# Attention scores by pairs of heads, each head on its own 64 rows of the array

**Trace summary.** The page is one execution under the profiler, slowest core; times in us unless marked ns, Lnnn a source line. Parts: engine busy times, 40 slices in busy tenths (PEclk is TensorE's granted clock), DMA queues, the critical chain, the costliest instruction groups (busy, mean ns, idle before and its releaser), DMA issues.

```text
span 4275.4 us, 81554 instructions
## 1 busy us (share of the span) xinstructions
PE 4117.0 (96%) x27603; PEld 2510.2 (59%) x27603; DVE 2786.4 (65%) x4762; ACT 2046.6 (48%) x3423; POOL 407.8 (10%) x192
## 2 busy tenths in 40 slices
PE   3999999999999999999999999999999999999998
PEld 1555655656656665656555666565656556656665
DVE  4766666666657666676666667666666666667665
ACT  0245454554545445454544555455454444545444
POOL 3010001000100010010000100010010001000100
PEclk6799999999999999999999999999999999999999
DMA  3212332133223322322232223212422232223222
GB/s 92 53 36 44 78 51 54 36 72 62 39 59 62 61 42 51 76 41 53 57 59 53 41 65 66 54 36 59 74 39 54 46 67 56 39 68 61 53 42 46
DMA packets 134189, 234.72 MB, mean 55 GB/s; under 512 B 45700, under 2 KB 86684, under 8 KB 133724
## 3 DMA queue, kind: packets, MB, share of 16 engines
q1 hardware_dynamic: 114320, 226.43, 26.8%
q10 hardware_dynamic: 19404, 2.41, 0.5%
HBM read 23.95 MB, written 14.14 MB: 9 GB/s over the span
## 4 chain that ended last, share of the span: by engine, by line
PE 90%; DVE 5%; DMA 2%; issue 1%; ACT 1%; SPq 0%; POOL 0%; ACTq 0%; DVEq 0%; POOLq 0%
PE ps_s L855 32%; PE ps_m L831 19%; PE ps_u L866 18%; PE ps_m L823 9%; PE ps_m L789 4%; DVE mx L608 3%; PE ps_m L885 2%; PE ps_m L798 2%; DMA rsum<-rec_b 1%; PE ps_m L838 1%; PE ps_m L871 1%; DVE rel_b L603 1%; PE ps_m L754 1%; ACT rel_a L459 1%; PE ps_m L778 1%
## 5 line engine op out<-in xcount | busy, mean ns | idle before, releaser
L498 ACT ACTIVATE probs<-ps_s 128x512 f32<-128x512 f32 x3072 | 1793.1, 598 | 1611.8 <-PE ps_s L855 1035.4
L608 DVE TENSOR_REDUCE mx<-ps_m 128x1 f32<-128x512 f32 x3136 | 2043.8, 685 | 312.9 <-PE ps_m L831 300.8
L831 PE MATMUL ps_m<-kk,qa 128*128 128x512 f32 x3136 | 1350.2, 444 | 26.0 <-DVE rel_b L603 19.9
L855 PE MATMUL ps_s<-qa,kk 128*128 128x512 f32 x3072 | 1281.5, 417 | 19.0 <-issue 18.8
L855 PE MATMUL ps_s<-qb,kk 128*128 128x512 f32 x3072 | 1225.3, 399 | 0.0
L831 PEld LDWEIGHTS ps_m<-kk,qa 128*128 128x128 f32 x3136 | 593.2, 193 | 692.5 <-issue 434.4
L866 PE MATMUL ps_u<-probs,vv 128*32 128x512 f32 x6176 | 839.3, 616 | 26.7 <-DVE att L704 26.2
L855 PEld LDWEIGHTS ps_s<-qa,kk 128*128 128x128 f32 x3072 | 589.4, 192 | 211.6 <-issue 84.8
L855 PEld LDWEIGHTS ps_s<-qb,kk 128*128 128x128 f32 x3072 | 589.5, 192 | 108.8
L603 DVE TENSOR_TENSOR rel_b<-ps_m,rel_a 128x512 fp32r<-128x512 f32 x200 | 183.2, 917 | 519.5 <-ACT rel_a L459 519.5
L823 PE MATMUL ps_m<-qx,tab 128*128 128x32 bf16 x9600 | 426.9, 205 | 31.5 <-POOL qx L416 31.2
(11 more groups left out here) (85 smaller groups left out, 1229.3 us busy)
## 6 DMA issues: line engine op xcount, KB each, us to landing
qa<-rel_a SPq DMA_DIRECT2D x392, 128.0 KB, 3.1
qb<-rel_b SPq DMA_DIRECT2D x98, 512.0 KB, 12.7
qa<-qk_a SPq DMA_DIRECT2D x392, 64.0 KB, 2.6
qb<-qk_b SPq DMA_DIRECT2D x98, 256.0 KB, 6.7
out_x<-xtok SPq DMA_DIRECT2D x17, 768.0 KB, 3.9
kk<-qk_a SPq DMA_DIRECT2D x196, 64.0 KB, 2.5
kk<-qk_b SPq DMA_DIRECT2D x196, 64.0 KB, 2.6
xtok<-out_x SPq DMA_DIRECT2D x9, 768.0 KB, 4.9
```

Source lines behind the costliest of these rows:

```text
L498: nc.scalar.activation(probs[:, unit % RING, HALF * step:HALF * step + HALF], ps_s[n % BANKS][:], ACT.Exp).then_inc(exp_done, 1)
L608: nc.vector.tensor_reduce(mx[:, j, n // 2, n % 2:n % 2 + 1], bank[no % BANKS][:], AX.X, ALU.max).then_inc(free[no % BANKS], 1)
L831: nc.tensor.matmul(dst[:], qa[p][:, j, P * (n // 2):P * (n // 2) + P], kk[p][:, j, HALF * (n % 2):HALF * (n % 2) + HALF], start=True, stop ...
L855: last = nc.tensor.matmul(ps_s[n % BANKS][:], kk[p][:, j, P * c:P * c + P], stack[:, j, cols], start=m == 0, stop=m == 1)
```

**Old kernel.**

| what | before |
|---|---|
| median of 3 runs | 4278.44 us (4268.58 to 4289.18) |
| the profiled execution: its own time | 4277.18 us |
| its span in the trace | 4275.4 us |
| mean granted TensorE clock | 0.965 |
| TensorE (PE) busy | 4117.0 us, 96% |
| VectorE (DVE) busy | 2786.4 us, 65% |
| ScalarE (ACT) busy | 2046.6 us, 48% |
| GpSimd (POOL) busy | 407.8 us, 10% |
| DMA moved | 234.72 MB, mean 55 GB/s |

**Reference program.**

```python
x = x + attention(group_norm(x))          # twice, with weights L0 and L1

attn = q * scale @ k.T                     # 1024 x 1024 for each head
attn = attn + rel_h[..., :, None] + rel_w[..., None, :]   # rel = q . table, per key row and key column
attn = softmax(attn)
out = (attn @ v) @ proj_w + proj_b
```

**Change tried.** The four heads of a group become two pairs. One head of a pair has partitions 0 to 63 of every stack, the other 64 to 127, so each matmul of a score covers 64 rows, and a score half takes three of them (`ka` with `qa`, `kb` with `qb`, `kc` with `qc`) where it took two over 128 rows. A unit is now one chunk of keys, one half of the queries and both heads of a pair: three matmuls for the first head, then three for the second. The order of units is half by half, where it was head by head with both halves. A piece for the maxima is two matmuls, one for each head, into two of the three banks. The wait ahead of a unit's scores covers both of its banks. The stacks are filled by 38 transfers a group (28 before), for the group after the next one, at the end of a group. The copy of the output sums out of PSUM is made in two halves. The core of the diff:

```diff
+SLOTS = 2 * RING
+PAIRS = HPG // 2
+TILE = 64
...
+    rest = pair_pieces()
+    room = {u: 2.1 - sum(DVE_US[kind] for step in at[u] for kind, _ in step) - EXTRA_US.get(u, 0)
+            for u in range(FIRST_MAX, LAST_MAX + 1)}
+    every, due, total = len(rest) / sum(room.values()), 0, len(rest)
+    for u in range(FIRST_MAX, LAST_MAX + 1):
+        for step in (1, 2):
+            due += room[u] * every / 2
+            while rest and total - len(rest) < due - 0.2:
+                at[u][step].append(rest.pop(0))
+                if rest and rest[0] == ("max", (1, 3)):
+                    at[u][step].append(("turn", 0))
+    at[LAST_MAX][2] += rest
+    at[LAST_MAX + 1][1].insert(0, ("turn", 1))
...
+        qa = [sb(f"qa{p}", [P, PAIRS, 2, T], F32R) for p in range(2)]
+        qb = [sb(f"qb{p}", [P, PAIRS, T], F32R) for p in range(2)]
+        qc = [sb(f"qc{p}", [P, PAIRS, T], F32R) for p in range(2)]
+        ka = [sb(f"ka{p}", [P, PAIRS, T], F32R) for p in range(2)]
+        kb = [sb(f"kb{p}", [P, PAIRS, T], F32R) for p in range(2)]
+        kc = sb("kc", [P, T], F32R)
...
+                for jj in range(PAIRS):
+                    for t in range(2):
+                        j, r = 2 * jj + t, TILE * t
+                        q_head = qk_a[j:GC:HPG, :].rearrange("c (a t) -> c a t", a=1).to_broadcast([HD, 2, T])
+                        w_head = rel_a[0][j:P:HPG, :].rearrange("k (a t) -> k a t", a=1).to_broadcast([W, 2, T])
+                        for dst, src in ((qa[p][r:r + HD, jj], q_head), (ka[p][r:r + HD, jj], qk_a[GC + j:P:HPG, :]),
+                                         (qa[p][r + HD:r + 48, jj], w_head),
+                                         (qa[p][r + 48:r + TILE, jj, 0], rel_a[1][j:GC:HPG, :]),
+                                         (qa[p][r + 48:r + TILE, jj, 1], rel_a[1][GC + j:P:HPG, :])):
+                            sp.dma_start(dst.bitcast(F32), src).then_inc(a_placed[jj], 16)
                 sp.wait_ge(qkb_ready, done + 1)
-                for j in range(HPG):
-                    head(j)
-                q = slice(0, GC)
-                rel = [slice(r, r + 32) for r in RELROW]
-                for dst, src in ((qb[p][0:HD], qk_b[q, :]), (qb[p][HD:2 * HD], qk_b[q, :]),
-                                 (qb[p][rel[0]], rel_b[0][:]), (qb[p][rel[1]], rel_b[1][:])):
-                    sp.dma_start(dst.bitcast(F32), src).then_inc(b_placed, 16)
-
-            def place_max(j, p, turn_no, i):
+                for piece in range(9):
+                    for t in range(2):
+                        r, q, k = TILE * t, slice(t, GC, 2), slice(GC + t, P, 2)
+                        dst, src = ((qb[p][r:r + 16], qk_a[q, :]), (qb[p][r + 16:r + 32], qk_b[q, :]), (qb[p][r + 32:r + 48], qk_b[q, :]),
+                                    (kb[p][r:r + 16], qk_b[k, :]), (kb[p][r + 16:r + 32], qk_a[k, :]), (kb[p][r + 32:r + 48], qk_b[k, :]),
+                                    (qc[p][r:r + 32], rel_b[0][t:P:2, :]),
+                                    (qb[p][r + 48:r + 64], rel_b[1][t:GC:2, :]),
+                                    (qc[p][r + 32:r + 48], rel_b[1][GC + t:P:2, :]))[piece]
+                        sp.dma_start(dst.bitcast(F32), src).then_inc(b_placed, 16)
...
+                        if step == 0:
+                            for n in (2 * unit, 2 * unit + 1):
+                                act.wait_ge(scores_ready, i * (GPR * UNITS * 2) + n + 1)
+                                if n >= HPG:
+                                    act.wait_ge(pv_done, i * (GPR * CHUNKS * 2) + n // HPG)
+                                nc.scalar.activation(slot(n), ps_s[n % BANKS][:], ACT.Exp).then_inc(exp_done, 1)
...
+            def row_max(jj, n, no, i):
+                for t in range(2):
+                    written(dve, no + t, i)
+                    at = CHUNKS * t + n // 2
+                    nc.vector.tensor_reduce(mx[:, jj, at, n % 2:n % 2 + 1], bank[(no + t) % BANKS][:], AX.X,
+                                            ALU.max).then_inc(free[(no + t) % BANKS], 1)
...
-            def scores_for_max(arg, p, group, no, i):
-                j, n = arg
+            def scores_for_max(jj, n, p, group, no, i):
+
                 if n == 0:
-                    pe.wait_ge(ak_placed[j], 16 * N_AK * (group + 1))
-                dst = bank_for(no, i)
-                nc.tensor.matmul(dst[:], qa[p][:, j, P * (n // 2):P * (n // 2) + P], kk[p][:, j, HALF * (n % 2):HALF * (n % 2) + HALF],
-                                 start=True, stop=True).then_inc(full[no % BANKS], 1)
-
-            def turn_max(j, group, no, i):
-                pe.wait_ge(max_ready, HPG * group + j + 1)
+                    pe.wait_ge(a_placed[jj], 16 * N_A * (group + 1))
+                dst = [bank_for(no + t, i) for t in range(2)]
+                for t in range(2):
+                    rows = tile_rows(t)
+                    nc.tensor.matmul(dst[t][:], qa[p][rows, jj, n % 2, P * (n // 2):P * (n // 2) + P],
+                                     ka[p][rows, jj, HALF * (n % 2):HALF * (n % 2) + HALF],
+                                     start=True, stop=True).then_inc(full[(no + t) % BANKS], 1)
...
-            def scores(s, u, half, group, i):
-
-                c, j, p = u // HPG, u % HPG, s % 2
-                n = 2 * (s * UNITS + u) + half
-                if u == 0 and half == 0:
+            def scores(s, u, group, i):
+
+                half, c, jj, p = u // (2 * CHUNKS), u % (2 * CHUNKS) // 2, u % 2, s % 2
+                n = 2 * (s * UNITS + u)
+                if u == 0:
                     pe.wait_ge(b_placed, 16 * N_B * (group + 1))
-                if c == 0 and half == 0:
-                    pe.wait_ge(max_placed[j], 16 * (group + 1))
-                exps(i * (2 * GPR * UNITS) + n + 1 - BANKS)
-                cols = slice(HALF * half, HALF * half + HALF)
-                for m, stack in enumerate((qa[p], qb[p])):
-                    last = nc.tensor.matmul(ps_s[n % BANKS][:], kk[p][:, j, P * c:P * c + P], stack[:, j, cols],
-                                            start=m == 0, stop=m == 1)
-                last.then_inc(scores_ready, 1)
-
-            def pv(s, c, half, first, last_chunk):
+                if u < 2:
+                    pe.wait_ge(max_placed[jj], 32 * (group + 1))
+                exps(i * (2 * GPR * UNITS) + n + 2 - BANKS)
+                cols, keys = slice(HALF * half, HALF * half + HALF), slice(P * c, P * c + P)
+                for t in range(2):
+                    rows = tile_rows(t)
+                    for m, (k, q) in enumerate(((ka[p][:, jj, keys], qa[p][:, jj, c // (CHUNKS // 2), cols]),
+                                                (kb[p][:, jj, keys], qb[p][:, jj, cols]), (kc[:, keys], qc[p][:, jj, cols]))):
+                        one = nc.tensor.matmul(ps_s[(n + t) % BANKS][:], k[rows], q[rows], start=m == 0, stop=m == 2)
+                        if m == 2:
+                            one.then_inc(scores_ready, 1)
+
+            def pv(s, half, c, first, last_chunk):
 
                 p = s % 2
                 cols = slice(HALF * half, HALF * half + HALF)
                 for j in range(HPG):
                     r = slice(HROWS * j, HROWS * j + HROWS)
-                    slot = (s * UNITS + c * HPG + j) % RING
-                    last = nc.tensor.matmul(ps_u[r, cols], vv[p][:, c, r], probs[:, slot, cols], start=first, stop=last_chunk)
+                    n = 2 * (s * UNITS + half * 2 * CHUNKS + 2 * c) + j
+                    last = nc.tensor.matmul(ps_u[r, cols], vv[p][:, c, r], slot(n), start=first, stop=last_chunk)
```

More of the change, by code:

```diff
@@ L49, with pair_pieces, width @@
 GN_EPS = 1e-5
[L50 to L60, removed]
-    for j in range(HPG):
[L62 to L66, removed]
+MAXROW = 48
+MARKS = 2 * PAIRS * 3 + 1
+N_A = 10
+N_B = 18
+def pair_pieces():
+    return [("max", (jj, n)) for jj in range(PAIRS) for n in range(2 * CHUNKS)]
+def width(piece):
+    return 2 if piece[0] == "max" else 1
 def round_pieces(s):
@@ L78, in round_pieces @@
         places.update({(10, 1): ("gn", 0), (13, 1): ("gn", 1)})
-    places[0, 1] = ("turn", HPG - 1)
     for (u, step), piece in places.items():
         at[u][step].append(piece)
[L83 to L93, removed]
+    rest = pair_pieces()
[11 more added lines that the diff above has]
+    at[LAST_MAX + 1][1].insert(0, ("turn", 1))
     return at
-MAX_UNIT = 4
+FIRST_MAX, LAST_MAX = 4, 29
 SUMS_AT, REC_AT = (4, 0), (8, 0)
+COPY_AT = (2, 18)
+RECIPROCALS_AT = 6
 V_AT = {(1, 2): ("v", 0), (3, 1): ("vt", 0)}
-QK_AT = {(17, 0): ("qk", 0), (18, 0): ("qk", 1), (21, 2): ("q2", 0),
-         (24, 0): ("rel", 0), (26, 0): ("rel", 1), (28, 0): ("rel", 2), (30, 0): ("rel", 3)}
-SHARE = {"qk": 0, "v": 1, "q2": 0, "vt": 0, "rel": -1, "turn": 0, "norm": 0, "proj": 0, "xt": -1, "gn": -1}
+QK_AT = {(18, 0): ("qk", 0), (19, 0): ("qk", 1), (22, 2): ("q2", 0),
```

(115 more changed lines are left out.)

69 lines of the change are left out of this document (29 added, 40 removed).

**Outcome.** The kernel now needs 28.0% more time.

The changed kernel takes 5465.26 us (5449.97 to 5495.72) against 4273.51 us for the kernel before on the same chip: the ratio is 1.280, with a 95% interval of 1.272 to 1.287. The profiled execution took 5449.97 us, with a span of 5448.1 us.

What follows compares the result with a forecast made beforehand. TensorE was taken to bound the kernel, at 90% of the chain. Overlap saving 3.7 us a group, against 4 us for exponentials and 1 us for maxima, gave +1.3 us a group, about 60 us: 4335 us, range 4110 to 4600.

Steps and rivals of the forecast that it cites:

- the sum: Per group: 3.7 us less in matmul slots, 4 us more for exponentials, 1 us more for maxima; net +1.3 us, about 60 us.
- Three and three lets only one of six matmuls run beside another: Score matmuls of a pair, started in order: only the second head's first joins the first head's third; four slots a unit.
- The forecast saving of 3.7 us a group: TensorE's matmul slots: 176 a group, 40.5 us, where the kernel before has 192, 44.2 us; 177 us less in all.
- The prediction's case of full overlap, 4110 us: Strongest way to a faster kernel: overlap is full and new waits hide behind VectorE's old ones; faster had 0.35.
- the new waits: TensorE waiting for the previous unit's first exponential, 4 us a group, and for two of three maxima banks, 1 us a group.
- its tails: TensorE: a tail added ahead of each of the 16 values steps, within the forecast's 176 slots a group.
- For the exponentials the prediction had 4 us a group: Scores wait for the previous unit's first exponential: 0.25 us for each of 16 units without a values step.
- For the maxima, two of three banks at once, it had 1 us a group: Maxima pieces need two of three banks at once, which VectorE takes 2 x 0.685 us to empty: 1 us a group.

**Why the prediction was wrong.**

The prediction was 4335 us (4110 to 4600) and the kernel took 5465 us. Slower was forecast, with a chance of 0.53 and a price of about 60 us, but the larger part of the loss came from a term that the sum did not hold, so that the direction says little for the argument.

**The main cause is a queue of transfers, which the sum did not contain.** The prediction counted matmul slots and waits for ScalarE and VectorE, and gave no price to the fill of the stacks, though the change takes it from 28 to 38 transfers and adds 1.3 MB a group. That is the step that failed. The two small transfers with the reciprocals of the softmax sums are sent when some 30 of the 38 have been issued. The fill's pieces of 16 or 32 rows of SBUF drain at 120 GB/s with the DMA engines full; the first piece of the reciprocals starts 9.6 us after its issue and the last ends 20.9 us after, at the median (1.2 and 2.5 us before). In one group of the trace the matmul that needs them ran 23 us after the issue. TensorE waited 690 us for them in all (24 us before), 14.4 us a group, and ran on at half its clock after each of the long waits: the clock was at its lower level for 1619 us, where it was 301 us before.

With the last 18 of the 38 transfers issued only after the reciprocals had landed, and the matmuls as they were, the changed kernel took 4698 us, 767 us less. With 12 more transfers of this kind (1.0 MB) in the kernel before, its `qb` transfers moved ahead of half of the heads, and no matmul changed, it took 5047 us, 778 us more. Adding 1.3 MB to the kernel before behind the reciprocals, or 4.2 MB of copies to HBM ahead of them, cost nothing (4269 and 4276 us): it is not the bytes, but what is still standing in the queues when a small urgent transfer joins them. What holds the first piece back for 9.6 us, the making of the fill's pieces or the DMA engines themselves, was not told apart.

The Trainium skill, "DMA: Bandwidth & Descriptors" (Issuing engines are not separate DMA queues), says that transfers started by ScalarE and by SyncE run on the same 16 DMA engines and interleave; the trace agrees: ScalarE's 16 KB took 20.9 us behind SyncE's fill, its pieces going between those of the fill. The Trainium skill, "SBUF — State Buffer" (Door 1), ties the speed of a transfer to how many of 16 ports its partitions reach; 16 neighbouring rows reach four, which by the page's 436 GB/s for all sixteen is an estimate of 109 GB/s. The 120 GB/s of the fill, a mix of 16 and 32 rows, and the 370 GB/s of copies of 128 rows would fit this, but no run shows it: the copies went to HBM and the fill to SBUF, and the number of rows was not varied by itself.

**"Three and three lets only one of six matmuls run beside another" was wrong, and in the kernel's favour.** Four slots of 0.23 us were forecast for a pair; it takes three, with both heads starting together, and the same in either order (4698 and 4696 us). The forecast saving of 3.7 us a group was too small: by count, the 128 score slots of a group become 96 and the 64 for the maxima become 32, which is 64 slots of 0.23 us, or 14.7 us a group. The prediction's case of full overlap, 4110 us, was mispriced as well. It is about the forecast's own four slots a unit without the new waits (177 us less); three slots a unit, with its tails kept, would be 48 slots less a group, about 530 us, and some 3750 us. The Trainium skill, "TensorE: Matmul & The Clock Gate" (Part 3, The mechanism), says that matmuls start and end strictly in program order. The trace of the changed kernel does not agree: the second head's first matmul starts at 2510.63, with the first head's first and ahead of its second at 2510.85, though it stands fourth in the program. The measurement decides.

**The new waits were seen, and one was mis-sized.** For the exponentials the prediction had 4 us a group, 192 us in all; measured were 131 us. For the maxima, two of three banks at once, it had 1 us a group, 48 us; measured were 327 us. With the score slots gone TensorE comes to the banks sooner than VectorE, at 2 x 0.685 us a pair, can empty them. In the changed kernel with the last 18 transfers later, where this wait was 317 us, reductions of half the columns (and the queries scaled down, so that the exponentials stay finite) cut it to 204 us and the time from 4698 to 4377 us.

**The clock was left out altogether, and so was what a wait costs beyond its idle time.** The prediction took every slot at the full clock. With the long wait gone, the changed kernel (4698 us) still stood at the lower of the two levels (1.2 and 2.4 GHz) for 1011 us, against 301 us in the kernel before, though TensorE was never idle for more than 3.5 us at a stretch inside the loop.

The 436 us by which this run is behind the kernel before add up like this. The slots that fell away are 706 us less over 48 groups. TensorE's idle time rose from 158 to 714 us, 555 us more; the waits for maxima, exponentials and stacks are 317 + 135 + 88 = 540 us of it. The 710 us more at half the clock cost at most 355 us. That makes some 200 us, so at least 230 us must lie in matmuls that are further apart than 0.23 us at the full clock. The timeline shows one place: a matmul ahead of a wait is not followed at 0.23 us but runs out (starts at 2488.00 and 2488.57 with 0.17 us idle between, so 0.40 us), and the first one behind idle time is followed after 0.34 us (2510.29 and 2510.63). At 0.17 and 0.11 us for each of 832 such waits, where the kernel before had 17, this is an estimate of 230 us. No run isolated it, nor the share of the clock; the shorter reductions gave back 322 us of the whole.

**What to carry to other kernels.**

When a change adds transfers, draw the fill on the time axis and ask what small transfer joins the queues while it drains: its price is the backlog, not its 16 KB, and issuing the later part of the fill behind it gave back 767 us here. Judge a backlog by the rate at which that form of transfer drains (120 GB/s for pieces of 16 or 32 rows here), not by the rate of a wide copy (370 GB/s). And work taken from a saturated TensorE becomes time only if the engines that empty its banks keep up; otherwise it becomes idle time, a broken stream of matmuls and, here, a lower clock as well.

**What the runs showed of the hardware.**

- Matmuls on different halves of the rows ran fully side by side, two in 0.23 us, and did so even when three of one half stood ahead of three of the other in the program.
- A transfer of 16 KB took 20.9 us at the median to land behind a fill between rows of SBUF, though ScalarE had issued it and SyncE the fill, and none of its pieces moved in the first 9 us in one group of the trace. Behind copies to HBM of 4.2 MB it took 4.9 us (2.5 us in the kernel before) and did not delay the matmul that needs it.
- Transfers between 16 or 32 rows of SBUF filled the DMA engines (share 0.95 or more) at 119 to 135 GB/s; copies of 128 rows to HBM filled them at 370 GB/s.
- With the long wait gone, TensorE busy for 85% of the span and no idle stretch over 3.5 us inside the loop, the granted clock still stood at half speed for 1011 of 4712 us; in the kernel before, busy for 96%, it was 301 of 4275 us.
- In a stream, 512-column matmuls started 0.23 us apart; one ahead of a wait took 0.40 us beside the idle time, and the first pair behind an idle stretch was followed after 0.34 us.
